# A Flamingo-style megakernel on one core: contexts in pieces of twelve rows, ternary weights beside the last tile's expert rounds, and new orders at both ends

## The chip, the cores and the metric

The kernel runs on one core of a Trainium2 chip. The metric is the device time of one execution in microseconds, as a median of several runs. Times of single instructions come from one profiled execution. The engines are called PE (matrix multiplication; its weight loads are PEld), DVE (vector), ACT (scalar functions), POOL (GpSimd) and SP, which here issues nearly all DMAs.

## The reference

There are 8 batches of 56 tokens with 128 features, and for each batch a context of 1500 rows with 128 features.

```python
x = x + tanh(g_xattn[0]) * L0_xattn(layernorm(x), ctx, ctx)   # 16 heads of 8, softmax over 1500 rows
x = x + tanh(g_ffn[0])   * L0_ffn(layernorm(x))               # 8 experts, the best 2 per token
x = x + tanh(g_xattn[1]) * L1_xattn(layernorm(x), ctx)        # 16 heads of 64, K and V of one head from layernorm(ctx)
x = x + tanh(g_ffn[1])   * L1_ffn(layernorm(x))               # BitLinear, depthwise conv, SiLU, BitLinear
```

L1_xattn normalises each context row by its own mean and variance before one projection to 64 key and 64 value features; a SiLU-gated feed-forward on the tokens is added to it. A BitLinear layer rounds its weights to −1, 0 or 1 after division by their mean magnitude (`weight_quant`), and each token's input to 8 bits after scaling with the token's largest magnitude (`act_quant`).

## The kernel before

**Tiling.** The 448 tokens lie in four tiles of 112 rows (two batches each). Tiles 0 to 2 are called near and tile 3 far: the loops over the experts and the last layer run over the near tiles first and the far tile second. A context's 1500 rows are twelve tiles of 125 rows, or three chunks of 500 columns of its transpose `xT`. `ctxN` and `QS` hold contexts in rows (125 partitions, twelve rows of 128 in each), `xT` the transposed context (128 partitions, 1500 columns).

**Stages.** About 1 to 41 us: layernorm, first queries and keys of context 0. To 218 us: layer 0's attention, one step for each batch. To 298 us: the experts in 16 rounds, `r` = 0 to 7 near and 8 to 15 far. To 336 us: layer 1's first keys and queries. To 584 us: layer 1's attention, eight steps of about 29.5 us. To 613 us: what is left of the feed-forward, first of the near and then of the far tile. The order of each engine's program is written out by hand; engines meet at semaphores only.

**Experts.** In round `r` PE makes the hidden layer (L1877), the next round's inputs (`weighed`, L1719) and, with `down(r - 1)` (L1864), the output of the round before; DVE adds that (L1145, L1147, `moe`), and `down` of a round waits for the sum of the round before it. Between two sums DVE takes pieces of the statistics of contexts 1 to 7, `stats1`: twelve passes (L827) and a thirteenth item of five small steps (L842 to L846) for each context, in the numbers that `STATS_BY_ROUND` gives for each near round. Contexts 2 and 3 are loaded into `ctxN` (L553), 4 to 7 into `QS` (L558); SP issues them in the order 2, 4, 5, 3, 6, 7, then the BitLinear weights `bw` (L574, L575). Each load of context b waits until the statistics of context b − 2 are taken from the buffer (4 and 5 excepted).

**Items.** An item is a piece of work on one chunk of one context that each engine has its own part in. K and V make layer 0's keys (L1559, L743, L1294) and values, M the products whose row maxima (L763) softmax subtracts, R those maxima's transposes. For layer 1, C multiplies four tiles of 125 columns of `xT` as weights with the projection `wkv` (L1566; DVE scales the rows, L753, in the set-up, ACT in the attention loop), and T transposes the resulting keys (L1553). There are 24 C items of eight matmuls: 9 for contexts 0 to 2 in the set-up, 15 in the loop. `xT`'s columns and `ctxN`'s rows must follow the same order, since DVE's statistics belong to a C item's rows.

**First queries.** 16 heads, `query(h)` on PE (L1942), each followed by its split into high and low halves on ACT and DVE (L1227), `negate` (L1948) and M products (L1577). Before the queries stand, on DVE, `weight_means` (L866), `weight_scales` (L871, L872) and `ternary` (L877 to L882), the BitLinear weights' rounding; on PE the means' sum (L1931).

**End.** `sums` (L1655) adds the probabilities over rows with a matmul by ones, after DVE and POOL have summed the tiles. Then `hidden_back` (L1690), `hidden_maximum` (L1028), `hidden_scale` (L1034 to L1037), `hidden_rounded` (L1041 and its clip L1042), `hidden_whole` (ACT, L1339), `hidden_again` (L1700), copies on ACT (L1525, L1529) and `lin2` (L1711) bring the second BitLinear; the far tile's convolution (L995 to L1009 on DVE) stands between.

Of the kernel before, what the change touches and what calls it, by code (L numbers as in the profile page):

```python
# [27 lines left out]
RT = 2 * S  # L28
# [26 lines left out]
STATS_BY_ROUND = (8, 15, 15, 11, 9, 10, 14, 9)  # L55
# [4 lines left out]
FAR_OUT, FAR_Z, FAR_LOGITS, DISPATCH, BIAS = 0, 2, 3, 4, 5  # L60
CONTEXT0_IN, T0_BANKS = (7, 8, 9), (5, 2, 3)
# [137 lines left out]
def build(nc, t, out):  # L199
    ctx = ExitStack()  # L200
    with ctx:
# [177 lines left out]
        def stats_context(b):  # L379
# [10 lines left out]
        wqs = sb("wqs", [128, 8])  # L390

# [9 lines left out]
            hq_clipped hq_ready hq_tr identb_ready lin1_done lin2_done logit_ready  # L401
# [20 lines left out]
        ctx_h = t["ctx_1024"].rearrange("b (t p) d -> b p t d", t=NT)  # L422
# [174 lines left out]
        def _(pool):  # L597
# [93 lines left out]
        def _(v):  # L691
# [176 lines left out]
            def weight_scales():  # L868

                v.wait_ge(E["wmean_done"], 1)  # L870
                link(nc.vector.tensor_scalar(wqs[:, 2:4], bank[1][:, 0:2], 1.0 / (D * FF), EPS, ALU.mult, ALU.max), "wmean_read")  # L871
                link(nc.vector.reciprocal(wqs[:, 4:6], wqs[:, 2:4]))  # L872
# [157 lines left out]
            def hidden_scale(part):  # L1030
# [5 lines left out]
                link(nc.vector.tensor_scalar(sc, sc, 0.5, None, ALU.mult))  # L1036
                link(nc.vector.tensor_scalar(sm1[0:RT, 23, ts], inv, wqs[0:RT, 6:7], None, ALU.mult))  # L1037

            def hidden_rounded(i):

                link(nc.vector.tensor_scalar(h2[:, i], hidden_rows(i), sm1[0:RT, 20, i:i + 1], ROUND, ALU.mult, ALU.add))  # L1041
                signal(nc.vector.tensor_scalar(h2[:, i], h2[:, i], ROUND + 127.0, ROUND - 128.0, ALU.min, ALU.max), "hq_clipped")  # L1042
# [9 lines left out]
            def step(A, L, s, par):  # L1052

                for p in range(NH2):
# [41 lines left out]
                    if L.n == 1 and s == B - 1:  # L1096
                        near_tail(p)
                    t_, odd = divmod(p - 3, 2)
                    if L.n == 1 and odd == 0 and t_ >= 1 and (s == B - 1 or t_ not in ADDED_BY_POOL):
                        add_tile(nc.vector, v, A, s, 1, t_)  # L1100

# [27 lines left out]
            for c in range(NCH):  # L1129
                item(A0, L0, "K", c, K1_BANK[c], 1, 1)  # L1130
# [39 lines left out]

            attended(1)
            logits, best, second, winner = routing(1)
            parts = iter([(b, k) for b in range(1, B) for k in range(NT + 1)])
            for r in range(ROUNDS):
# [23 lines left out]
                if r == NE + 1:  # L1198
                    v.wait_ge(E["xw_ready"], NE)
                    normalised(x, z, 3, PARTS[0])  # L1200

# [9 lines left out]
            weight_means()  # L1211
# [5 lines left out]
            weight_scales()  # L1217
            ternary(0)
            ternary(1)
            signal(nc.vector.memset(wqs[:, 7:8], -ROUND))  # L1220
            link(nc.vector.tensor_scalar(wqs[:, 6:7], wqs[:, 3:4], tgates[:, 3:4], None, ALU.mult))
# [18 lines left out]
            add_tile(nc.vector, v, A1, B - 1, 1, NT - 1)  # L1240
# [16 lines left out]
            for i in range(NTT - 1):  # L1257
                hidden_rounded(i)
# [15 lines left out]
        def _(a):  # L1274
# [55 lines left out]
            def conv_tanh(part, c):  # L1330

                a.wait_ge(E["conv_done"], FC * part + c + 1)
                done(nc.scalar.activation(uT(1, c, part), uT(0, c, part), ACT.Tanh, scale=0.5), "conv_tanh")

# [86 lines left out]

            a.wait_ge(k_in, counts["k_in"])
# [3 lines left out]
            item(A0, L0, "K", 1, K0_BANK[1], 0, 0)  # L1426
# [7 lines left out]
            for g in range(4):  # L1434
# [5 lines left out]
                if g == 0:  # L1440
# [589 lines left out]
```

## Time and profile before

| | us |
|---|---|
| median of three runs | 616.14 (614.82 to 616.35) |
| profiled execution | 614.59 |
| its span, first to last instruction | 613.0 |
| PE busy in the span | 543.5 |
| DVE busy | 462.8 |
| ACT busy | 330.2 |
| POOL busy | 205.5 |

The span is what the profile covers; 1.59 us of the profiled execution lie around it. All start times below count from the span's start. A timeline row gives start, duration, engine, line, operation, output and inputs, the shape and how often; square brackets hold the idle time of the engine just before and what ended it. Rows that begin with the same engine and line follow each other in the program.

### The profile page before, as it was taken

The page shows a single profiled execution, that of the slowest core. Times are in us where ns is not written, and L with a number is a line of the kernel's source. Part 1 is how long each engine was busy: PE and PEld are TensorE (multiplying, and loading weights), DVE is VectorE, ACT ScalarE, POOL GpSimd, SP SyncE. Part 2 cuts the span into 40 slices and gives each one's busy share as a digit, 9 for nine tenths or more (in the row PEclk, how much of TensorE's full clock was granted, in tenths as well). Part 3 has the DMA queues.
Part 4 walks back from the last instruction along what each step waited for, and adds up shares of the span by engine and source line. Part 5 has one row for each costly group of instructions (what it writes and reads, how often), then busy time and mean ns, then how long its engine had stood idle before and what let it go on. Part 6 is the DMA issues. An engine that isn't in the chain of part 4 may idle for free.

```text
span 613.0 us, 12162 instructions
## 1 busy us (share of the span) xinstructions
PE 543.5 (89%) x4450; PEld 322.0 (53%) x4450; DVE 462.8 (76%) x1047; ACT 330.2 (54%) x724; POOL 205.5 (34%) x245
## 2 busy tenths in 40 slices
PE   4778899999999897789988999999999999899844
PEld 2336566677677676669943334443444353355333
DVE  4877778878875755767488697978888888656896
ACT  2435677776775875344535563646464645343414
POOL 1400000000000146443000747575757667544500
PEclk9879999999999999798979999999999999999885
DMA  5341513744668233043410000201100000000000
GB/s 142 81 120 33 134 56 79 196 121 77 192 166 180 84 101 101 27 112 91 110 63 0 2 14 0 65 17 47 46 19 0 14 1 14 1 2 0 1 1 15
DMA packets 40498, 38.63 MB, mean 63 GB/s; under 512 B 16784, under 2 KB 32504, under 8 KB 40440
## 3 DMA queue, kind: packets, MB, share of 16 engines
q1 hardware_dynamic: 40440, 37.87, 23.4%
q8 instruction: 35, 0.57, 0.4%
q14 instruction: 23, 0.19, 0.1%
HBM read 26.42 MB, written 0.23 MB: 43 GB/s over the span
## 4 chain that ended last, share of the span: by engine, by line
PE 44%; DVE 11%; DMA 2%; ACT 1%; issue 1%; POOL 0%; DVEq 0%; POOLq 0%; ACTq 0%
PE bank L1644 12%; PE bank L1614 6%; PE bank L1577 5%; PE bank L1616 5%; PE bank L1566 3%; DVE mxc L763 3%; PE bank L1864 2%; PE bank L1942 2%; DMA QS<-in_ctx 2%; PE bank L1979 1%; PE bank L1877 1%; DVE rsum L806 1%; PE bank L1655 1%; DVE st L827 1%; PE bank L1553 1%
## 5 line engine op out<-in xcount | busy, mean ns | idle before, releaser
L763 DVE TENSOR_REDUCE mxc<-bank 128x1 f32<-128x500 f32 x336 | 213.8, 667 | 70.1 <-PE bank L1577 67.1
L1380 ACT ACTIVATE P<-bank 125x448 f32<-125x448 f32 x240 | 122.4, 546 | 62.4 <-PE bank L1616 41.4
L435 POOL TENSOR_TENSOR partial<-w,partial 125x448 f32<-125x448 f32 x69 | 80.2, 1184 | 15.4 <-ACT w L1380 12.5
L654 POOL TENSOR_TENSOR MB<-mx,mmask 128x224 bf16<-128x224 f32 x16 | 9.6, 600 | 222.8 <-DVE mx L769 188.4
L1609 PE MATMUL bank<-QS,KS 128*128 128x224 bf16 x384 | 66.5, 265 | 4.6 <-ACT P L1380 3.1
L1614 PE MATMUL bank<-QS,KS 128*128 128x448 bf16 x192 | 68.5, 357 | 0.9 <-ACT QB L1308 0.9
L1616 PE MATMUL bank<-QB,KS 128*128 128x448 bf16 x192 | 68.0, 354 | 0.0
L1577 PE MATMUL bank<-KS,QS 128*128 128x500 bf16 x168 | 62.4, 379 | 4.4 <-DVE mxc L763 4.4
L1380 ACT ACTIVATE w<-bank 125x448 f32<-125x448 f32 x96 | 49.7, 546 | 28.2 <-PE bank L1616 27.2
L435 POOL TENSOR_TENSOR partial<-P,partial 125x448 f32<-125x448 f32 x39 | 48.5, 1250 | 4.0 <-ACT P L1380 2.6
L1609 PEld LDWEIGHTS bank<-QS,KS 128*128 128x128 bf16 x384 | 32.9, 100 | 29.3 <-ACT P L1380 10.1
L1864 PE MATMUL bank<-w,O 128*112 128x128 f32 x256 | 34.4, 293 | 11.6 <-DVE moe L1147 11.6
L1644 PE MATMUL bank<-P,values 125*64 125x448 f32 x192 | 43.1, 556 | 0.0
L1644 PE MATMUL bank<-w,values 125*64 125x448 f32 x192 | 42.6, 548 | 0.6 <-ACT w L1380 0.6
L1614 PEld LDWEIGHTS bank<-QS,KS 128*128 128x128 bf16 x192 | 18.8, 98 | 42.7 <-issue 21.4
L1577 PE MATMUL bank<-halves,QB 128*128 128x500 bf16 x84 | 32.5, 398 | 7.6 <-DVE mxc L763 7.1
L1632 PE MATMUL bank<-P,values 125*32 125x168 f32 (+1 forms) x1152 | 38.8, 263 | 0.0
L1864 PEld LDWEIGHTS bank<-w,O 128*112 128x112 f32 x256 | 32.2, 194 | 12.4 <-DVE moe L1147 12.4
L1577 PE MATMUL bank<-partial,QB 128*128 128x500 bf16 x84 | 32.0, 391 | 4.0 <-DVE mxc L763 4.0
L1632 PEld LDWEIGHTS bank<-P,values 125*32 125x32 f32 x1152 | 29.7, 109 | 10.2 <-issue 4.1
L1559 PE MATMUL bank<-xT,wkT 128*128 128x500 f32 x48 | 27.7, 662 | 7.3 <-DMA xT<-in_ctxT 7.3
L1461 ACT ACTIVATE O<-bank,b 128x336 f32<-128x336 f32 (+1 forms) x64 | 25.2, 448 | 16.2 <-PE bank L1877 15.8
(214 smaller groups left out, 918.9 us busy)
## 6 DMA issues: line engine op xcount, KB each, us to landing
xT<-in_ctxT SPq DMA_DIRECT2D x16, 750.0 KB, 4.4
KS<-halves SPq DMA_DIRECT2D x48, 93.8 KB, 2.7
KS<-partial SPq DMA_DIRECT2D x32, 93.8 KB, 2.4
ctxN<-in_ctx SPq DMA_DIRECT2D x4, 750.0 KB
QS<-in_ctx SPq DMA_DIRECT2D x4, 750.0 KB
w<-in_L_ffn_w SPq DMA_DIRECT2D x2, 1024.0 KB
KS<-O SPq DMA_DIRECT2D x16, 93.8 KB, 2.2
KS<-KS SPq DMA_DIRECT2D x8, 187.5 KB, 2.5
```

The costliest lines, as they stand in the source:

```text
L435: unit.tensor_tensor(SP[:, half, :], a, other, ALU.add).then_inc(A[f"sum{half}"], 1)
L763: nc.vector.tensor_reduce(mxc[:, rt * NCH + j:rt * NCH + j + 1], bank[(c + par) % 2][:, 0:CH], AX.X, ALU.max)\
L1380: nc.scalar.activation(probabilities(L, k), score_bank[k % RING_S][0:KT, 0:HALF], ACT.Exp, scale=scale)\
L1461: done(nc.scalar.activation(hT[:, r % 2, c, ts.start * RT:ts.stop * RT], bank[2 + c][:, 0:n], ACT.Relu, bias=b1[:, e, c:c + 1]), "hidden_r ...
L1559: nc.tensor.matmul(side_bank(bk, kind, par)[:, 0:CH], wkT[:], xT[:, par, c * CH:c * CH + CH], start=True, stop=True).then_inc(A["kproj"], 1)
L1577: nc.tensor.matmul(bank[(c + par) % 2][:, 0:CH], (QM if L.n == 0 else QS)[:, bass.ds(b, 1), rows].rearrange("p o n -> p (o n)"), khi[par][ ...
L1609: last = nc.tensor.matmul(dst[:, j * 224:j * 224 + 224], KS[:, par, g, keys], QS[:, bass.ds(b, 1), g * 224:g * 224 + 224].rearrange("p o n ...
L1614: nc.tensor.matmul(dst[:, 0:HALF], main_keys(b)[:, keys], QS[:, bass.ds(b, 1), cols].rearrange("p o n -> p (o n)"), start=True, stop=False)
L1616: last = nc.tensor.matmul(dst[:, 0:HALF], low_keys(b)[:, keys], QB[:, bass.ds(b, 1), cols].rearrange("p o n -> p (o n)"), start=False, sto ...
L1632: last = nc.tensor.matmul(acc_bank[par][32 * g:32 * g + 32, lo:lo + n_], VS0[:, par, t_, g, first:first + 32], probabilities(L, 2 * t_ + h ...
L1644: last = nc.tensor.matmul(acc_bank[par][rows, 0:n_], KV[:, 1 + b % 3, t_, :], p, start=(t_ == 0), stop=(t_ == NT - 1), tile_position=(0, L ...
L1864: last = nc.tensor.matmul(bank[6][0:RT, k * 128:k * 128 + 128], hT[:, r % 2, c, i * RT:i * RT + RT], w2[:, e, c, :], start=(k == 0 and c = ...
```

## The change

**Context rows.** `ctx_h` now gives each of the 125 partitions twelve neighbouring rows (6144 B in a row) where it gave rows 125 apart (twelve pieces of 512 B). C items therefore read every twelfth column of `xT` as weights; V items, of layer 0, still read neighbours.

**Statistics.** Context 1's thirteen pieces stand ahead of `attended(1)`, the last of attention's sums on DVE, and the near rounds share the other 78.

**Ternary weights.** `weight_means` goes to round 8, the means' matmul, the scales and the first ternary matrix to round 10, the second to round 12. The first query no longer waits for the means to be read; the far dispatch's transposes do. The transposes of context 1's keys no longer wait for DVE to read context 2's C rows (only the last one waits for the first of these), and the first M item does.

**Start.** The clearing of QM follows the layernorm; ACT loads its table with an exponential of one column ahead of the first key; the order of keys K and queries q is K0, tokens, q0, K1, q1, K2, q2, q3. Context 1's keys are made after M items 4, 8 and 11 (10, 13 and 16 before), and their low halves on DVE after 8, 11 and 14 (after all M items before).

**End.** The last tile's probabilities are summed by four more matmuls on PE in place of DVE and POOL's additions; `add_tile` stands ahead of `near_tail` in the last step. The first pass of `hidden_rounded` for tiles 0 to 2 goes from DVE to ACT, behind the far convolution's tanh, and DVE only clips; the far `hidden_whole` stands ahead of the copies of the near tiles on ACT, and the far `hidden_again` ahead of the near `lin2` on PE.

```diff
-STATS_BY_ROUND = (8, 15, 15, 11, 9, 10, 14, 9)
+STATS_AHEAD, STATS_BY_ROUND = NT + 1, (9, 11, 11, 9, 9, 10, 11, 8)
+K1_AT, K1_LOW_AT = (4, 8, 11), (8, 11, 14)
+MEANS_AT = 8
...
-        ctx_h = t["ctx_1024"].rearrange("b (t p) d -> b p t d", t=NT)
+        ctx_h = t["ctx_1024"].rearrange("b (p t) d -> b p t d", t=NT)
...
-                sum_tiles(s, MAX_ROWS_TILE, NT)
+                sum_tiles(s, MAX_ROWS_TILE, NT - (s == B - 1))
...
-            signal(nc.vector.memset(QM[:].rearrange("p b n -> p (b n)").bitcast(fp32), 0.0), "qm_zero")
             v.wait_ge(x_in, counts["x_in"])
             layernorm(x, z, 0)
+            signal(nc.vector.memset(QM[:].rearrange("p b n -> p (b n)").bitcast(fp32), 0.0), "qm_zero")
...
+            def hidden_clipped(i):
+
+                if i < NTT - 1:
+                    v.wait_ge(E["hq_rounded"], i + 1)
                 signal(nc.vector.tensor_scalar(h2[:, i], h2[:, i], ROUND + 127.0, ROUND - 128.0, ALU.min, ALU.max), "hq_clipped")
...
-            for c in range(2):
-                item(A0, L0, "K", c, K0_BANK[c], 0, 0)
+            item(A0, L0, "K", 0, K0_BANK[0], 0, 0)
             v.wait_ge(w_in, counts["w_in"])
             stack_queries(0)
+            item(A0, L0, "K", 1, K0_BANK[1], 0, 0)
+            stack_queries(1)
             item(A0, L0, "K", 2, K0_BANK[2], 0, 0)
-            stack_queries(1)
             stack_queries(2)
             for c in range(L0.nmax):
                 if c == NCH:
                     stack_queries(3)
                 item(A0, L0, "M", c, None, 0, 0)
-            for c in range(NCH):
-                item(A0, L0, "K", c, K1_BANK[c], 1, 1)
+                if c in K1_LOW_AT:
+                    k = K1_LOW_AT.index(c)
+                    item(A0, L0, "K", k, K1_BANK[k], 1, 1)
...
+            parts = iter([(b, k) for b in range(1, B) for k in range(NT + 1)])
+            for _ in range(STATS_AHEAD):
+                stats1(*next(parts))
             attended(1)
             logits, best, second, winner = routing(1)
-            parts = iter([(b, k) for b in range(1, B) for k in range(NT + 1)])
...
+                if r == MEANS_AT:
+                    weight_means()
+                elif r == MEANS_AT + 2:
+                    weight_scales()
+                    ternary(0)
+                elif r == MEANS_AT + 4:
+                    ternary(1)
...
-            weight_means()
...
-            weight_scales()
-            ternary(0)
-            ternary(1)
...
-            for i in range(NTT - 1):
-                hidden_rounded(i)
...
+            hidden_clipped(0)
             hidden_maximum(NTT - 1)
             hidden_scale(1)
+            hidden_clipped(1)
+            hidden_clipped(2)
             hidden_rounded(NTT - 1)
...
+            for i in range(NTT - 1):
+                hidden_rounded(i)
             hidden_whole(0)
+            hidden_whole(1)
             for k in range(2):
...
-            hidden_whole(1)
...
+                    in_order, by_rows = xT[:, par].rearrange("d (t p) -> d t p", t=NT), xT[:, par].rearrange("d (p t) -> d t p", t=NT)
                     for k in range(TPC):
-                        kk = (c * TPC + k) * KT
-                        last = nc.tensor.matmul(side_bank(bk, kind, par)[0:KT, k * 128:k * 128 + 128], xT[:, par, kk:kk + KT],
+                        last = nc.tensor.matmul(side_bank(bk, kind, par)[0:KT, k * 128:k * 128 + 128],
+                                                (in_order if kind == "V" else by_rows)[:, c * TPC + k],
                                                 wvT[:] if kind == "V" else wkv[:], start=True, stop=True)
...
+                if final:
+                    need(pe, A["exps"], NH2 * B)
+                    for g in range(2):
+                        last = nc.tensor.matmul(bank[7][64 * g:64 * g + 64, 0:HALF], ones[0:KT, 0:64],
+                                                probabilities(L1, 2 * NT - 2 + g),
+                                                start=False, stop=True, tile_position=(0, 64 * g), skip_group_check=True)
...
                     if part == 0:
                         pe.wait_ge(E["logit_ready"], 2)
                     else:
-                        pe.wait_ge(A1["v_ready"], NCH)
+                        pe.wait_ge(E["wmean_read"], 1)
...
+                if r == MEANS_AT + 2:
+                    pe.wait_ge(A1["v_ready"], NCH)
+                    pe.wait_ge(E["wabs_ready"], 2)
+                    done(nc.tensor.matmul(bank[7][:, 0:2], ones[:], wqs[:, 0:2], start=True, stop=True), "wmean_done")
...
-            pe.wait_ge(A1["v_ready"], 3 * NCH)
             for c in range(NCH):
+                if c == NCH - 1:
+                    pe.wait_ge(A1["v_ready"], 2 * NCH + 1)
                 item(A1, L1, "T", c, T1_SECOND[c], None, 1, 1)
-            pe.wait_ge(E["wabs_ready"], 2)
-            done(nc.tensor.matmul(bank[1][:, 0:2], ones[:], wqs[:, 0:2], start=True, stop=True), "wmean_done")
...
-            pe.wait_ge(E["wmean_read"], 1)
...
+                    if c == 0:
+                        pe.wait_ge(A1["v_ready"], 3 * NCH)
...
             hidden_again(0)
+            hidden_again(1)
             lin2(0)
-            hidden_again(1)
             lin2(1)
```

## Rows read from the trace of the kernel before

**Rows 1.** The page, part 1: busy us, share of the span and instructions of engines.

```profile
PE 543.5 (89%) x4450; PEld 322.0 (53%) x4450; DVE 462.8 (76%) x1047; ACT 330.2 (54%) x724; POOL 205.5 (34%) x245
```

**Rows 2.** Timeline of PE, near rounds: start, duration, instruction, count, idle time before, releaser.

```profile
230.25 2.79 PE L1864 MATMUL bank<-w,O 128*112 128x128 f32 x24
...
235.54 2.79 PE L1864 MATMUL bank<-w,O 128*112 128x128 f32 x24
...
249.18 4.85 PE L1864 MATMUL bank<-w,O 128*112 128x128 f32 x24 [8.10 <-DVE moe L1147]
...
269.02 2.87 PE L1864 MATMUL bank<-w,O 128*112 128x128 f32 x24 [0.75 <-DVE moe L1147]
...
275.99 4.38 PE L1864 MATMUL bank<-w,O 128*112 128x128 f32 x24 [2.24 <-DVE moe L1147]
```

**Rows 3.** Timeline of DVE, near rounds, where the contexts' loads are waited for.

```profile
245.91 2.44 DVE L827 BATCH_NORM_STATS2 st<-ctxN 125x6 f32<-125x128 f32 x12 [7.54 <-DMA ctxN<-in_ctx]
...
265.33 0.68 DVE L827 BATCH_NORM_STATS2 st<-QS 125x6 f32<-125x128 f32 x3 [2.50 <-DMA QS<-in_ctx]
...
274.30 0.87 DVE L827 BATCH_NORM_STATS2 st<-QS 125x6 f32<-125x128 f32 x4 [1.81 <-DMA QS<-in_ctx]
```

**Rows 4.** Windows: busy time by engine, then granted clock, DMA share, GB/s.

```profile
225.00:230.00 5.00, 5.00 (x36) 4.21 (x35) 2.92 (x13) 3.18 (x8) 3.11 (x8) 1.00 0.36 99
...
314.00:316.00 2.00, 2.00 (x5) 0.73 (x3) 1.85 (x6) 0.59 (x2) 0.00 (x0) 0.50 0.99 366
```

**Rows 5.** Timeline of PE, layer 1's first queries.

```profile
312.49 1.64 PE L1942 MATMUL bank<-zT,wq 128*128 128x392 f32 x2 [0.85 <-DVE wqs L871]
...
318.25 0.82 PE L1942 MATMUL bank<-zT,wq 128*128 128x392 f32 x2
...
332.15 0.82 PE L1942 MATMUL bank<-zT,wq 128*128 128x392 f32 x2
```

**Rows 6.** Timeline of SP's queue: issues of the contexts' and BitLinear weights' loads.

```profile
213.99 0.28 SPq L553 DMA_DIRECT2D ctxN<-in_ctx  x1
216.40 10.76 SPq L558 DMA_DIRECT2D QS<-in_ctx  x2
230.09 4.92 SPq L553 DMA_DIRECT2D ctxN<-in_ctx  x1
...
269.61 0.44 SPq L575 DMA_DIRECT2D bw<-in_bw2T  x1
```

**Rows 7.** Timeline of DVE, a far round's sum and the ternary weights.

```profile
292.78 0.35 DVE L1147 SCALAR_TENSOR_TENSOR moe<-bank,sm,moe 112x128 f32<-112x128 f32 x1 [1.68 <-PE bank L1864]
...
309.84 1.26 DVE L866 TENSOR_REDUCE wqs<-bw 128x1 f32<-128x512 f32 x2
...
312.47 0.48 DVE L877 TENSOR_SCALAR bw<-bw,wqs 128x512 f32<-128x512 f32 x1
...
314.96 0.43 DVE L882 TENSOR_SCALAR bw2t<-bw 128x512 bf16<-128x512 f32 x1
```

**Rows 8.** Timeline of DVE, start.

```profile
30.62 1.85 DVE L763 TENSOR_REDUCE mxc<-bank 128x1 f32<-128x500 f32 x3 [1.40 <-PE bank L1577]
...
37.60 2.02 DVE L743 SCALAR_TENSOR_TENSOR O<-bank,bk,partial 128x500 bf16<-128x500 f32 x3
```

**Rows 9.** Timelines of PE, DVE and ACT, end (one row each).

```profile
585.10 0.97 PE L1655 MATMUL bank<-partial,ones 125*64 125x448 f32 x4 [1.06 <-DVE partial L435]
...
597.42 0.75 DVE L1041 TENSOR_SCALAR ctxN<-bank,sm 112x512 f32<-112x512 f32 x1
...
603.03 1.93 ACT L1339 ACTIVATE QS<-ctxN,wqs 112x512 bf16<-112x512 f32 x3
```

**Rows 10.** Lines L842, L843, L1566: ns min/median/max, first to last start us, shapes.

```profile
L842 DVE TENSOR_TENSOR partial<-st x8: 179/180/216, 214.0 to 277.7; 125x12 f32<-125x12 f32 x8
...
L843 DVE TENSOR_TENSOR partial<-partial x8: 171/172/173, 214.2 to 277.9; 125x12 f32<-125x12 f32 x8
...
L1566 PEld LDWEIGHTS bank<-wkv,xT x192: 183/188/335, 271.6 to 499.9; 128*125 128x125 f32 x192
```

More of the change, by code:

```diff
@@ L390, in build @@
         wqs = sb("wqs", [128, 8])
+        table_row = sb("table_row", [128, 1])
+        round_column = sb("round_column", [128, 1])
         k_in, w_in, v_in, moe_in = sem("k_in"), sem("w_in"), sem("v_in"), sem("moe_in")
@@ L870, in weight_scales @@
                 v.wait_ge(E["wmean_done"], 1)
-                link(nc.vector.tensor_scalar(wqs[:, 2:4], bank[1][:, 0:2], 1.0 / (D * FF), EPS, ALU.mult, ALU.max), "wmean_read")
+                link(nc.vector.tensor_scalar(wqs[:, 2:4], bank[7][:, 0:2], 1.0 / (D * FF), EPS, ALU.mult, ALU.max), "wmean_read")
                 link(nc.vector.reciprocal(wqs[:, 4:6], wqs[:, 2:4]))
@@ L1095, in step @@
                         gate(GATE_AT.index((s, p - 1)))
-                    if L.n == 1 and s == B - 1:
-                        near_tail(p)
                     t_, odd = divmod(p - 3, 2)
@@ L1100, in step @@
                         add_tile(nc.vector, v, A, s, 1, t_)
+                    if L.n == 1 and s == B - 1:
+                        near_tail(p)
             def prepare(A, L, places):
@@ L1200, in _ @@
                     normalised(x, z, 3, PARTS[0])
+                if r == MEANS_AT:
[5 more added lines that the diff above has]
+                    ternary(1)
+                elif r == MEANS_AT + 5:
+                    signal(nc.vector.memset(wqs[:, 7:8], -ROUND))
+                    signal(nc.vector.memset(round_column[:], ROUND))
+                    link(nc.vector.tensor_scalar(wqs[:, 6:7], wqs[:, 3:4], tgates[:, 3:4], None, ALU.mult))
             for c in range(NCH):
@@ L1333, in conv_tanh, with hidden_rounded @@
                 done(nc.scalar.activation(uT(1, c, part), uT(0, c, part), ACT.Tanh, scale=0.5), "conv_tanh")
+            def hidden_rounded(i):
+                a.wait_ge(E["hidden_scaled"], 1)
+                done(nc.scalar.activation(h2[:, i], hidden_rows(i), ACT.Identity, bias=round_column[0:RT], scale=sm1[0:RT, 20, i:i + 1]),
+                     "hq_rounded")
             def hidden_whole(part):
@@ L1420, in prepare @@
                         item(A, L, kind, c, bk, b, b)
+            a.wait_ge(fill, filled["half"])
+            nc.scalar.activation(table_row[:], powers[:, 0, 0:1], ACT.Exp)
             a.wait_ge(k_in, counts["k_in"])
@@ L1439, in _ @@
                 done(nc.scalar.activation(q0(g), q0_bank[g][:, 0:TOK], ACT.Identity, bias=bq0[:, g:g + 1]), "q0_hi")
-                if g == 0:
-                    item(A0, L0, "K", 2, K0_BANK[2], 0, 0)
-                else:
+                if g < 2:
+                    item(A0, L0, "K", g + 1, K0_BANK[g + 1], 0, 0)
+                if g > 0:
                     mask(g - 1)
@@ L1651, in sums @@
                 A = A1
+                final = isinstance(b, int) and b == B - 1
                 for half in range(2):
-                    need(pe, A[f"sum{half}"], (NT - 1) * (b + 1))
+                    need(pe, A[f"sum{half}"], (NT - 1) * (b + 1) - final)
                 for g in range(2):
                     last = nc.tensor.matmul(bank[7][64 * g:64 * g + 64, 0:HALF], ones[0:KT, 0:64], SP[:, g, :],
-                                            start=True, stop=True, tile_position=(0, 64 * g), skip_group_check=True)
+                                            start=True, stop=not final, tile_position=(0, 64 * g), skip_group_check=True)
+                if final:
[4 more added lines that the diff above has]
+                                                start=False, stop=True, tile_position=(0, 64 * g), skip_group_check=True)
                 last.then_inc(A["sums_mm"], 1)
@@ L1815, in _ @@
                                       start=True, stop=True), "q0_proj")
-                if g == 0:
-                    item(A0, L0, "K", 2, K0_BANK[2], None, 0, 0)
+                if g < 2:
+                    item(A0, L0, "K", g + 1, K0_BANK[g + 1], None, 0, 0)
             pe.wait_ge(v_in, counts["v_in"])
@@ L1826, in _ @@
                 item(A0, L0, "M", c, None, None, 0, 0)
[L1827 to L1828 removed]
+                if c in K1_AT:
                     pe.wait_ge(E["q0_lo"], 4)
+                    k = K1_AT.index(c)
                     item(A0, L0, "K", k, K1_BANK[k], None, 1, 1)
```

15 lines of the change are left out of this document (4 added, 11 removed).

## The prediction, made before the change was run

> **What bounds the kernel now.** I began with the busy shares of the page: PE is busy 89% of the span and nothing else comes near [rows 1]. So a saving counts where PE stands idle or runs at the lower clock, or where it is spared work. The engine timelines name three such places, and the change touches each.
>
> *The contexts' statistics.* Next to tiles 0 to 2's expert rounds, VectorE (DVE) takes the LayerNorm statistics of contexts 1 to 7. An undisturbed round is 5.29 us of PE work, from the `down` at 230.25 to the one at 235.54 [rows 2]. Then PE stands 8.10 us ahead of the `down` at 249.18, released by DVE's sum `moe`; and DVE, whose order is fixed, had stood 7.54 us for the load of context 3 until 245.91 [rows 2, 3]. Two more stalls of DVE for loads (2.50 and 1.81 us) lead to PE's wait of 2.24 us ahead of the round's last `down` at 275.99 [rows 2, 3]. After each long wait the clock is lower: the two `down`s take 4.85 and 4.38 us in place of 2.79 [rows 2].
>
> *The way to layer 1's queries.* The first `query` waits 0.85 us for DVE to read the weight means, the only use of that wait being the order of bank 1, and PE's granted clock is 0.50, the 1.2 GHz level, still at 314 to 316; from 318.25 to 332.15 twelve queries with their maxima take 13.90 us, 1.158 us each [rows 4, 5].
>
> *Both ends.* The start is a chain of row maxima on DVE that waits for PE's M products; the end is the far tile's chain, in which PE waits for DVE and ACT. Between them lies layer 1's attention, 250 us in which PE hardly waits; the change moves nothing there except how C items read their weights.
>
> **Part by part.** All sums are made in the profiled execution, 614.59 us with a span of 613.0 (1.59 us around it); the median of the runs is 616.14, so 1.55 us are added at the end.
>
> *1. Loads in larger pieces.* The loads move 99 GB/s at a DMA share of 0.36, while the transposed context, whose partitions are one run of 6000 B, moves 366 GB/s at 0.99 [rows 4]. Per unit of share that is 275 against 370 GB/s. A partition's twelve rows now lie in one run of 6144 B in place of twelve of 512 B. If the share stays (still 125 partitions) and each engine works as in the other load, the rate is 0.36 × 370 = 133 GB/s and a context of 768,000 B takes 5.8 us in place of 7.76. Bounds: no faster (7.76), or as the transposed one (768,000 B at 366 GB/s: 2.1 us) if all engines take part. I take 5.8, since the nearest row is the same load with the same partitions.
> The Trainium skill, "DMA: Bandwidth & Descriptors", section "Why a DMA increments its semaphore by 16 and not by 1", says that the engines of a transfer are the largest number up to 16 that divides the slowest dimension, which for 125 is 5. The share of 0.36 [rows 4] agrees with about that, and by this rule the case of all engines falls away.
> The queue's order is context 2 (issued at 213.99), 4 and 5 (from 216.40), then 3 (230.09) [rows 6]. Context 1's statistics now stand ahead of attention's last sums, so the request for 3 comes earlier, but it lies behind 4 and 5 in any case. Four loads from 214 on end at 245.9 before, which is 4 × 7.76 and a lead of about 1 us; with 5.8 they end at 214 + 1 + 23.2, near 239, and I take 240 for 245.9, the bounds being 224 and 245.9.
> PE then: context 3 is wanted a round sooner, as the new round sizes ask for seven of its twelve pieces ahead of the second round's sum. Before, that sum let PE go 3.27 us after the landing (249.18 against 245.91); five pieces fewer spare 5/12 of 2.44, so the third `down` goes at 240 + 2.3 = 242.3, again after a wait and at the lower clock. From such a `down` to the eighth it took four rounds and 26.81 us, of which 0.75 and 2.24 were waits [rows 2]; without these and with one more round of 5.29 it is 29.1, so the eighth goes at 271.4. At full length (2.79 in place of 4.38) it ends 6.2 us earlier than before. Contexts 6 and 7, whose loads wait for buffers that DVE frees, may cost a part of their old stalls; I take **5.0 us gained**, bounds 0.6 (the loads take as long as now) and 14 (no load late: of 8.10, 0.75, 2.24 and the two `down`s' 2.06 and 1.59 over 2.79, together 14.7).
>
> *2. Ternary weights beside the far tile's rounds.* This adds to DVE: 1.26 us of weight means, six passes from 312.47 to 314.96 of 0.43 to 0.49 each, and small scale steps, 4.7 us in all [rows 7]; and one small matmul to PE. In the far rounds DVE waits for PE (1.68 us ahead of the sum at 292.78 [rows 7]), so most of it is covered. Queued behind each piece is the next round's sum, for which PE's next `down` waits. The weights' loads, the last of which is issued at 269.61 [rows 6], have some 13 us until then. A piece of 1.26 or 1.9 us ahead of a sum with less idle time makes PE late by the rest. The dispatch's transposes also wait for the means to be read now. I take **0.9 us lost**, bounds 0 and 3.5 (three quarters of 4.7 uncovered).
>
> *3. First queries.* Without the means' wait and with the transposes of context 1 no longer behind context 2's C rows, the first query follows the end of those C rows, near 310.0, in place of 312.49, and DVE is free of the ternary passes (until 315.4 [rows 7]) for the maxima. If the clock holds, 15 queries at 1.158 from 310.0 put the last at 327.4, against 332.15 [rows 5]: **4.8 us gained**. If PE still falls to 0.50 for the first ones, only the 2.5 us of the start are gained. DVE's own work behind it (21 maxima and 8 subtractions, about 17 us) then starts at 311 and ends near 328.5, so it doesn't bind much earlier; bounds 2.5 and 5.5.
>
> *4. Start.* Moving the 3.04 us clearing of QM, the early table load and the new order of K and queries is set against M's start, which waits for the last value products and the masked queries. PE has no long wait ahead of it, so I give them nothing. The low halves of context 1 (2.02 us after the maxima at 37.60) move into the maxima's chain, of which one wait for PE was 1.40 us [rows 8]; at 37.60 they were next to POOL's mask. So 2.02 against 1.40 and what shorter waits leave, with one mask of queries moved behind another K: **0.3 us lost**, bounds 0.8 gained and 1.5 lost.
>
> *5. End.* PE's wait of 1.06 us for the last tile's sum goes, for four more matmuls of the same shape (four take 0.97) [rows 9]: about 0.4 gained. DVE's rounding passes of the near tiles, from 597.42 on, no longer stand ahead of the far tile's convolution, which then starts when PE and ACT bring it, about 1.4 us earlier (two of the three pairs of passes, of which the first takes 0.75 [rows 9], lie behind the moment when the convolution's first product is there). But ACT gets three passes of some 0.7 us ahead of `hidden_whole` (1.93 us at 603.03 [rows 9]), about 2.1 us, DVE keeps three clips, and the copies of the near tiles' hidden rows, for which the near lin2 waits, now stand behind the far `hidden_whole` on ACT. The tiles' sums ahead of `near_tail` in the last step are the same instructions in another order: nothing, within 0.5. The sum is **0.4 us lost**, bounds 1.5 gained and 1.2 lost.
>
> *6. C items read every twelfth column.* The 192 loads of these weights take 188 ns now, from columns in a row [rows 10]; they will take theirs 48 B apart. No row shows PE doing that. The nearest is a DVE step on two operands at 24 B, 180 ns, against 172 for the same form on neighbours [rows 10]: 0.6 ns for each of its 12 elements. By that a load of 125 columns costs 75 ns more; the lower bound is nothing. Between them I take 0: both of that step's operands are strided and their arrays differ, so its 8 ns is an upper bound for the stride, and a load already takes 188/125 = 1.5 ns a column, more than twice the 0.6 in question. The other end is a rival.
> The Trainium skill, "Advanced Engine Details and Errata", section "SBUF Cachelines", speaks against the change: a line has 16 bytes, and an access pattern that hits each line once is slower. No row here shows it for PE; by that rule the rival c below decides, and the time would be nearer 620.6 than 608.0.
>
> *Sum*: 5.0 − 0.9 + 4.8 − 0.3 − 0.4 = 8.2, so 614.59 − 8.2 + 1.55 = **608.0** rounded. Its own range by the bounds, not all at once, is 603 to 613.
>
> **Rivals.**
> *a. The loads go on all engines.* Then context 3 lands near 224 and no load is late: 14 in place of 5.0, 599. Against it stands the share of 0.36, which hangs on 125 partitions [rows 4].
> *b. The loads are no faster*, as their engines, not their pieces, set the rate: 0.6 in place of 5.0, 612.4. For it: 512-byte pieces already keep these engines busy. That is also the case in which the change doesn't do what it says.
> *c. Slower: strided weights cost.* At 75 ns a load, and the 24 loads of context 0 hidden in the far rounds' waits [rows 2], 168 × 75 ns = 12.6 us, most of it in the attention loop where PE has no room: 620.6. It decides over the forecast from 8.2 / 168, 49 ns a load. For it: PE is the bound, so nothing hides it. Against it: 188 ns for 125 columns leaves each column some time.
>
> **Chances.** Forecast 0.48, a 0.12, b 0.13, c 0.27. A measurement of this kernel can tell about 0.3%, 1.8 us: faster means under 614.3, slower over 618.0. The forecast gives 0.45 to faster and 0.03 to the same; a 0.12 faster; b 0.09 faster, 0.03 the same, 0.01 slower; c 0.02 faster, 0.05 the same, 0.20 slower (its price may be any from 0 to 75 ns). Sums: 0.68, 0.11, 0.21. The range from 601 to 621 leaves out a, and little of c.
>
> **What would show it.** Right: DVE's wait for context 3 ends near 240 and the eighth near `down` goes near 272; queries follow each other at 1.16 us from some 10 us after the far rounds' end, at granted clock 1.00; C's weight loads stay at 188 ns and a step of the attention loop at its old length. Wrong: weight loads near 260 ns (c), context DMA share near 1 (a) or still 99 GB/s (b); PE waits for `moe` in the far rounds of over 1 us (part 2); the maxima's chain at the start longer by 2 us (part 4); `hidden_whole` on ACT later than 603 less the gains ahead of it (part 5).

## The result, and the profile after

The changed kernel takes 631.98 us (median of four runs, 631.1 to 632.58) against 615.74 for the kernel before: 1.0284 times as long, with a 95% interval of 1.0253 to 1.0315. The forecast was 608.0, faster. Its profiled execution has a span of 630.0 us, 17.0 more than before.

The engines' busy shares, from the page of the changed kernel:

```profile
PE 566.6 (90%) x4454; PEld 348.3 (55%) x4454; DVE 457.9 (73%) x1044; ACT 333.5 (53%) x728; POOL 205.0 (33%) x244
```

Against [rows 1] PE is busy 23.1 us longer with four more instructions, and its weight loads 26.3 us longer. So the time is in PE's work, and the view by source line says in which: the line that holds the V items (`wvT`) and the C items (`wkv`), ns min/median/max, first to last start, shapes:

```profile
L1593 PEld LDWEIGHTS bank<-wvT,xT x192: 187/188/198, 16.7 to 195.1; 128*125 128x125 f32 x192
...
L1593 PEld LDWEIGHTS bank<-wkv,xT x192: 335/366/367, 268.4 to 516.5; 128*125 128x125 f32 x192
```

Both forms load the same shape from the same buffer. The V items still read neighbouring columns and take 188 ns, which is what the C items took in [rows 10]; the C items now read every twelfth, 366 ns. The timeline of PE shows what it costs. Here are the third, seventh, eighth and last `down`, a block of eight and one of 24 C matmuls, and the first and last query:

```profile
241.68 4.91 PE L1898 MATMUL bank<-w,O 128*112 128x128 f32 x24 [6.67 <-DVE moe L1158]
...
265.85 2.78 PE L1898 MATMUL bank<-w,O 128*112 128x128 f32 x24
268.47 2.27 PE L1593 MATMUL bank<-wkv,xT 128*125 128x128 f32 x8
...
271.55 2.78 PE L1898 MATMUL bank<-w,O 128*112 128x128 f32 x24
...
293.31 1.13 PE L1898 MATMUL bank<-w,O 128*112 128x128 f32 x8 [0.51 <-DVE moe L1158]
...
295.23 6.49 PE L1593 MATMUL bank<-wkv,xT 128*125 128x128 f32 x24
...
313.01 0.90 PE L1979 MATMUL bank<-zT,wq 128*128 128x392 f32 x2 [0.64 <-DVE P L1234]
...
329.98 0.82 PE L1979 MATMUL bank<-zT,wq 128*128 128x392 f32 x2
```

Twenty-four C matmuls take 6.49 us. With neighbouring columns they take 2.80 (shown with the first experiment), so a load costs PE (6.49 − 2.80)/24 = 0.154 us more. The other steps of the forecast are in the same rows: the third `down` starts at 241.68 (forecast 242.3), the eighth at 271.55 (forecast 271.4) and is of full length, and 15 queries take 329.98 − 313.01 = 16.97 us, 1.131 each (forecast 1.158).

The loads themselves are as forecast. A window of the near rounds (busy times, then granted clock, DMA share and GB/s) and DVE's wait for context 3:

```profile
225.00:230.00 5.00, 5.00 (x35) 4.21 (x35) 4.69 (x23) 3.17 (x9) 3.81 (x10) 1.00 0.31 130
```

```profile
239.41 1.45 DVE L831 BATCH_NORM_STATS2 st<-ctxN 125x6 f32<-125x128 f32 x7 [9.18 <-DMA ctxN<-in_ctx]
```

130 GB/s against 99 [rows 4], where 133 was forecast; context 3 lands at 239.4, where 240 was, against 245.91 [rows 3]. The share of 0.31 is near 5 of 16 engines, and rival a is out. It agrees with the rule of the Trainium skill, "DMA: Bandwidth & Descriptors", section "Why a DMA increments its semaphore by 16 and not by 1", that the prediction set beside it.

The end, from ACT, PE and DVE of the changed kernel (where [rows 9] has 603.03 for the first `hidden_whole` of the near tiles):

```profile
617.69 2.10 ACT L1356 ACTIVATE ctxN<-bank,round_column,sm 112x512 f32<-112x512 f32 x3
619.68 0.72 ACT L1363 ACTIVATE QS<-ctxN,wqs 112x512 bf16<-112x512 f32 x1
620.90 2.18 ACT L1363 ACTIVATE QS<-ctxN,wqs 112x512 bf16<-112x512 f32 x3 [0.50 <-DVE ctxN L1052]
623.07 1.34 ACT L1553 COPY QB<-bank 128x672 bf16<-128x672 bf16 x2
```

```profile
600.66 0.92 PE L1684 MATMUL bank<-partial,ones 125*64 125x448 f32 x4
601.41 0.92 PE L1689 MATMUL bank<-w,ones 125*64 125x448 f32 x4
...
613.20 0.42 PE L1710 MATMUL bank<-ident,moe 112*128 112x112 f32 x1 [5.75 <-DVE moe L988]
...
624.46 1.95 PE L1746 MATMUL bank<-bw2t,QB 128*112 128x128 bf16 x16 [0.50 <-ACT QB L1553]
```

Both `lin2` blocks now run at the very end, behind ACT's seven passes and the copies after them, and the last addition on DVE follows them as one:

```profile
626.03 1.13 DVE L1059 SCALAR_TENSOR_TENSOR x<-bank,sm,x 112x128 f32<-112x128 f32 x4 [3.71 <-PE bank L1746]
```

**Where the 17 us are.** The table cuts each profiled span at five starts of PE: the first `down` of the near rounds, the last `down` of the far rounds, the first transpose of attention's maxima (L1587 before, L1615 after), the last sums (L1655, L1684) and the far tokens' transpose (L1675, L1710). Each entry is the difference of two such starts.

| us | before | after | after, neighbouring columns (e1) | before, fast loads alone (e4) |
|---|---|---|---|---|
| start to first near `down` | 225.1 | 224.4 | 226.7 | 224.8 |
| near and far rounds | 72.3 | 68.9 | 66.4 | 62.7 |
| to layer 1's attention | 38.5 | 40.5 | 33.4 | 36.9 |
| attention loop | 249.2 | 266.9 | 247.5 | 249.7 |
| sums to the far tokens | 12.4 | 12.5 | 12.5 | 12.4 |
| far tokens to the end | 15.5 | 16.8 | 16.7 | 15.5 |

The loop alone is 17.7 us longer than before, and 19.4 longer than in e1: 120 of the 192 loads lie in it, and 120 × 0.154 = 18.5. (Where the columns are neighbours, in the kernel before and in e1, e2, e4 and e9 to e12, this stage took 247.5 to 250.9 us, so one profile tells it to a few us only.) The matmuls of these 120 loads, in the loop alone, first in the change and then in e1, give the same price by their median, 427 − 273 = 154 ns:

```profile
L1593 PE MATMUL bank<-wkv,xT x120: 341/427/528, 375.2 to 516.6; 128*125 128x128 f32 x120
```

```profile
L1593 PE MATMUL bank<-wkv,xT x120: 272/273/375, 367.5 to 491.5; 128*125 128x128 f32 x120
```

### The profile page after: what moved, and what is told of

Same layout as the page of the kernel before. It is cut to its first block, busy times and chain, and to the rows that moved or that the text cites. A ratio compares the mean times of both kernels' runs of the same rounds, so it can differ in the third digit from the quotient of the medians.

```text
span 630.0 us, 12166 instructions
## 1 busy us (share of the span) xinstructions
PE 566.6 (90%) x4454; PEld 348.3 (55%) x4454; DVE 457.9 (73%) x1044; ACT 333.5 (53%) x728; POOL 205.0 (33%) x244
## 4 chain that ended last, share of the span: by engine, by line
PE 74%; DVE 14%; issue 4%; ACT 4%; DMA 3%; SPq 0%; POOL 0%; DVEq 0%; ACTq 0%; POOLq 0%
PE bank L1672 12%; PE bank L1593 11%; PE bank L1605 9%; DVE mxc L767 7%; PE bank L1642 6%; PE bank L1660 5%; PE bank L1644 5%; PE bank L1637 5%; PE bank L1898 4%; PE bank L1586 3%; DMA ctxN<-in_ctx 3%; PE bank L1911 2%; ACT P L1404 2%; PE bank L1979 2%; PE bank L2017 1%
## 5 line engine op out<-in xcount | busy, mean ns | idle before, releaser
L1593 PE MATMUL bank<-wkv,xT 128*125 128x128 f32 x192 | 53.5, 425 | 0.0
L1593 PEld LDWEIGHTS bank<-wkv,xT 128*125 128x125 f32 x192 | 52.0, 363 | 2.3 <-DVE rsum L810 1.4
L1898 PE MATMUL bank<-w,O 128*112 128x128 f32 x256 | 32.9, 285 | 7.4 <-DVE moe L1158 7.4
L1898 PEld LDWEIGHTS bank<-w,O 128*112 128x112 f32 x256 | 30.9, 187 | 8.1 <-DVE moe L1158 8.0
```

Of the source, the lines that this page charges most:

```text
L1593: last = nc.tensor.matmul(side_bank(bk, kind, par)[0:KT, k * 128:k * 128 + 128], (in_order if kind == "V" else by_rows)[:, c * TPC + k], w ...
L1898: last = nc.tensor.matmul(bank[6][0:RT, k * 128:k * 128 + 128], hT[:, r % 2, c, i * RT:i * RT + RT], w2[:, e, c, :], start=(k == 0 and c = ...
```

## The experiments

**One and two: the layout undone in two ways.** In e1 the transposed context is permuted in the layout of the kernel's input, ahead of the launch and so outside the measured time, so that contexts come in pieces of twelve rows *and* C items read neighbours. In e2 both are as before.

```diff
 e1
-    arrays["ctxT"] = np.ascontiguousarray(arrays["ctx_1024"].transpose(0, 2, 1))
+    arrays["ctxT"] = np.ascontiguousarray(arrays["ctx_1024"].reshape(B, KT, NT, D).transpose(0, 3, 2, 1).reshape(B, D, NK))
...
-    (in_order if kind == "V" else by_rows)[:, c * TPC + k],
+    in_order[:, c * TPC + k],
 e2
-        ctx_h = t["ctx_1024"].rearrange("b (p t) d -> b p t d", t=NT)
+        ctx_h = t["ctx_1024"].rearrange("b (t p) d -> b p t d", t=NT)
...
-    (in_order if kind == "V" else by_rows)[:, c * TPC + k],
+    in_order[:, c * TPC + k],
```

> The change with its columns of the transposed context permuted ahead of the launch, so that column t*125+p is row 12p+t: contexts still come in pieces of twelve rows, and C items read neighbouring columns as weights. Theory 1 (the strided weight loads cost 154 ns each, from 24 C matmuls in 6.49 us against 2.80): their cost goes whole, about 17.7 us in the attention loop and 9 ahead of it; 632.0 - 27 = 605 (602 to 608), weight loads at 188 ns. Theory 2 (the loads are longer but hidden, and the attention loop is late for another part of the change): loads at 188 ns, yet the time stays within 5 us of 632.

> The change with the contexts' layout of before (twelve pieces of 512 B for each partition, neighbouring columns as weights), all else as changed. Theory 1: as the run with permuted columns, but loads at 99 GB/s, so context 3 lands near 245 in place of 239: 605 + 5 = 610. Theory 2: within 5 us of 632, as the layout is not what costs.

Measured: e1 604.82 us, 0.9843 of before (0.9816 to 0.9871); e2 614.6, 1.0007 (0.9992 to 1.0022). Theory 2 is out in both. Theory 1 holds in e1, and the cost of the strided reads is 632.0 − 604.8 = 27.2 us (27.1 by the ratios). In e2 its 610 was missed by 4.6 us: the loads, which it priced at 5, are worth 614.6 − 604.8 = 9.8 us with the new round sizes, and with the old layout all the other edits together are worth nothing. Cut as in the table above, e2 gains 5.1 us on the way to attention (33.4) and loses 2.3 in the rounds (74.6), 1.2 at the end (16.7) and 2.0 ahead of the first near `down` (227.1), where its granted clock fell (see the last section). The rows of e1 that stand for the price, by line and in the timeline of PE:

```profile
L1593 PEld LDWEIGHTS bank<-wkv,xT x192: 183/188/189, 269.2 to 491.4; 128*125 128x125 f32 x192
```

```profile
242.31 5.13 PE L1898 MATMUL bank<-w,O 128*112 128x128 f32 x24 [5.03 <-DVE moe L1158]
...
295.00 2.80 PE L1593 MATMUL bank<-wkv,xT 128*125 128x128 f32 x24
```

**Three and four: the layout alone, on the kernel before.** e3 has pieces of twelve rows with strided C items, e4 pieces of twelve rows with permuted columns; nothing else is changed.

```diff
 e3
-        ctx_h = t["ctx_1024"].rearrange("b (t p) d -> b p t d", t=NT)
+        ctx_h = t["ctx_1024"].rearrange("b (p t) d -> b p t d", t=NT)
...
+                        by_rows = xT[:, par].rearrange("d (p t) -> d t p", t=NT)
...
-                        ... xT[:, par, kk:kk + KT],
+                        ... xT[:, par, kk:kk + KT] if kind == "V" else by_rows[:, c * TPC + k],
 e4
-        ctx_h = t["ctx_1024"].rearrange("b (t p) d -> b p t d", t=NT)
+        ctx_h = t["ctx_1024"].rearrange("b (p t) d -> b p t d", t=NT)
...
-    arrays["ctxT"] = np.ascontiguousarray(arrays["ctx_1024"].transpose(0, 2, 1))
+    arrays["ctxT"] = np.ascontiguousarray(arrays["ctx_1024"].reshape(B, KT, NT, D).transpose(0, 3, 2, 1).reshape(B, D, NK))
```

> The kernel before with the pieces of twelve rows alone, C items reading every twelfth column. Theory 1: 192 longer loads at 154 ns, some of them beside waits, 27 us lost, and some 5 gained by faster loads: 615.7 + 22 = 638 (634 to 643). Theory 2: 611 to 616.

> The kernel before with pieces of twelve rows and permuted columns, so that weights are neighbours: the faster loads alone. If the loads are worth the 5.0 us of the prediction without the new round sizes too: 610.7. If the old round sizes already stand where the landing no longer decides: 614 to 616.

Measured: e3 631.05 us, 1.0271 (1.0236 to 1.0305), 7 us under the value of theory 1 and 3 under its range; e4 604.08, 0.9826 (0.98 to 0.9853), 10.3 us less than before and twice the 5.0 that I gave the loads. The strided reads cost 631.05 − 604.08 = 27.0 us here too, so the miss in e3 is the loads' worth, 10 and not 5, and some 1.3 us in the time of before that it was added to (615.7, and 614.39 beside e3). The whole result of the change, and of its undoing in e1, is the context layout: e3 equals the change within 1 us, e4 equals e1.

Why the loads are worth twice the forecast, from PE and DVE of e4 (the line numbers are those of before):

```profile
235.21 2.79 PE L1864 MATMUL bank<-w,O 128*112 128x128 f32 x24
...
242.98 2.87 PE L1864 MATMUL bank<-w,O 128*112 128x128 f32 x24 [2.22 <-DVE moe L1147]
...
266.03 2.87 PE L1864 MATMUL bank<-w,O 128*112 128x128 f32 x24 [0.79 <-DVE moe L1147]
```

```profile
239.72 2.44 DVE L827 BATCH_NORM_STATS2 st<-ctxN 125x6 f32<-125x128 f32 x12 [1.68 <-DMA ctxN<-in_ctx]
```

Context 3 lands at 239.7, as in the changed kernel. But the round sizes of before ask for it one round later, ahead of the fourth `down`, so DVE waits 1.68 us for it and not 9.18, PE 2.22 and not 6.67, and both `down`s that ran at 1.2 GHz before (4.85 and 4.38 us, [rows 2]) take 2.87. The eighth starts at 266.03, 9.96 before that of [rows 2]. By the stages 9.6 us are gained in the rounds. Another 1.6 lie on the way to attention (38.5 and 36.9), where this is the first query:

```profile
302.52 0.90 PE L1942 MATMUL bank<-zT,wq 128*128 128x392 f32 x2 [0.95 <-DVE wqs L871]
```

PE waits as long for the means as in [rows 5] (0.95 and 0.85 us), yet this query takes 0.90 us where it took 1.64, at a granted clock of 1.00 where it was 0.50. Why the clock held here stays open.

**Five to eight: what a column's step costs.** The rows are dealt in groups so that a partition holds 2, 3, 4 or 6 neighbouring rows of each group; pieces are 1024 to 3072 B, and C items read every second to sixth column. All other edits of the change are kept. In the cut, STEP stands for 2, 3, 4 or 6; the two loads into `ctxN` and `QS` are grouped in the same way.

```diff
-        ctx_h = t["ctx_1024"].rearrange("b (p t) d -> b p t d", t=NT)
+        ctx_h = t["ctx_1024"].rearrange("b (g p t) d -> b p g t d", p=KT, t=STEP)
...
-    xT[:, par].rearrange("d (p t) -> d t p", t=NT)
+    xT[:, par].rearrange("d (g p t) -> d g t p", p=KT, t=STEP)
...
-    by_rows[:, c * TPC + k]
+    by_rows[:, (c * TPC + k) // STEP, (c * TPC + k) % STEP]
```

> The change with six groups of 250 rows, two neighbouring rows to a partition in each (pieces of 1024 B), so that C items read every second column (8 B apart). Theory A (a load pays for each new 16-byte line; the Trainium skill, "Advanced Engine Details and Errata", SBUF Cachelines): two columns to a line, load 188 ns, time near 606 if pieces of 1024 B load as fast as those of 6144 B, up to 614 if as slow as those of 512 B. Theory B (any step over one costs the same): 366 ns, 632. Theory C (in proportion to the step): about 204 ns, 607 to 616.

> The same with four groups and every third column (12 B apart, pieces of 1536 B). Theory A: three lines for four columns, a load between 188 and 366 ns. Theory B: 366 ns. Theory C: about 220 ns.

> The same with three groups and every fourth column (16 B apart, pieces of 2048 B). Theory A: a line for each column, the whole price, 366 ns, near 632. Theory B: 366 ns. Theory C: about 237 ns, near 613.

> The same with two groups and every sixth column (24 B apart, pieces of 3072 B). Theories A and B: 366 ns, near 632. Theory C: about 269 ns, near 618.

Measured: 611.0 us at step 2 (0.9957 of before, 0.9938 to 0.9975), and in one run each 617.5 at step 3, 625.93 at step 4, 624.68 at step 6. The weight loads by line, one row from each kernel.

Step 2:

```profile
L1593 PEld LDWEIGHTS bank<-wkv,xT x192: 191/194/198, 272.5 to 496.8; 128*125 128x125 f32 x192
```

Step 3:

```profile
L1593 PEld LDWEIGHTS bank<-wkv,xT x192: 247/258/261, 271.1 to 502.6; 128*125 128x125 f32 x192
```

Step 4:

```profile
L1593 PEld LDWEIGHTS bank<-wkv,xT x192: 302/325/327, 270.4 to 512.3; 128*125 128x125 f32 x192
```

Step 6:

```profile
L1593 PEld LDWEIGHTS bank<-wkv,xT x192: 291/312/316, 269.0 to 509.7; 128*125 128x125 f32 x192
```

Theory B falls at once (194 ns at step 2), and theory C with it: the rise is 6, 70 and 137 ns at steps 2, 3 and 4, and 124 at step 6. Theory A has the order right up to one new line for each column, which is step 4, with 194, 258 and 325 ns. That order agrees with the section of the Trainium skill that theory A names. From step 4 on theory A said 366 for all, and 325, 312 and 366 ns at 16, 24 and 48 B aren't one price. What makes 48 B dearer than 24 stays open; no further run was made for it.

**Nine to twelve: the other edits one by one**, all with fast loads and neighbouring columns. e9 is e1 with the round sizes of before. e10 also has the far tile's second BitLinear as before. e11 goes the other way: e4 plus only the ternary weights' new place and the earlier queries. e12 is e11 with the last tile's sums by PE (and, with them, the changed order of `add_tile` and `near_tail` in the last step), and so differs from e10 only by the start. In the cut, `final` switches on PE's four more matmuls.

```diff
 e9, against e1
-STATS_AHEAD, STATS_BY_ROUND = NT + 1, (9, 11, 11, 9, 9, 10, 11, 8)
+STATS_BY_ROUND = (8, 15, 15, 11, 9, 10, 14, 9)
...
-            for _ in range(STATS_AHEAD):
-                stats1(*next(parts))
 e10, against e9: on DVE, ACT and PE
+            for i in range(NTT - 1):
+                hidden_rounded(i)
...
-            for i in range(NTT - 1):
-                hidden_rounded(i)
             hidden_whole(0)
-            hidden_whole(1)
...
+            hidden_whole(1)
...
-            hidden_again(1)
             lin2(0)
+            hidden_again(1)
             lin2(1)
 e12, against e11
-                sum_tiles(s, MAX_ROWS_TILE, NT)
+                sum_tiles(s, MAX_ROWS_TILE, NT - (s == B - 1))
...
-                final = False
+                final = isinstance(b, int) and b == B - 1
...
-                    need(pe, A[f"sum{half}"], (NT - 1) * (b + 1))
+                    need(pe, A[f"sum{half}"], (NT - 1) * (b + 1) - final)
```

> The change with permuted columns (contiguous weights, fast loads), and the statistics' round sizes of before: no thirteen pieces ahead, (8, 15, 15, 11, 9, 10, 14, 9). Theory P (parts read off the traces add up): the new sizes want context 3 one round too early, so that PE waits 5.03 us for moe in place of 2.22 and runs one down at half speed; from the first to the eighth near down 44.5 us become 41.3, so 604.8 - 3.2 = 601.6. Theory Q (what one stage gives, another takes back): 604 to 606.

> As the run with old round sizes, and the far tile's second BitLinear as before: first rounding pass of tiles 0 to 2 on DVE ahead of the convolution, near copies ahead of the far hidden_whole on ACT, near lin2 ahead of the far hidden_again on PE; the last sums stay on PE. Theory P: from the far tokens' transpose to the end of the span 15.5 in place of 16.7 us, so 1.2 less: 600.4. Theory Q: 601.6 unchanged, as the copy out or POOL ends last anyway.

> The kernel before with permuted columns and faster loads, plus only the ternary weights beside the far rounds and the earlier first queries; start, round sizes and end as before. Theory P: 3.5 us of the way to attention gained, 0.5 lost in the far rounds: 604.1 - 3.0 = 601.1. Theory Q: 604.

> The same with the last tile's sums by PE too. Theory P: 1.06 us of waiting less, four more matmuls: 0.3 to 0.6 us less, 600.6; it differs from the run with old round sizes and old far end by the start alone, which should be worth 0 to 0.9 us. Theory Q: no difference.

| | us | ratio to before, 95% | rounds | to attention | far tokens to the end |
|---|---|---|---|---|---|
| e1 | 604.82 | 0.9843 (0.9816 to 0.9871) | 66.4 | 33.4 | 16.7 |
| e9 | 601.02 | 0.9797 (0.9776 to 0.9818) | 62.7 | 33.4 | 16.8 |
| e10 | 599.33 | 0.977 (0.9748 to 0.9792) | 63.6 | 33.4 | 15.5 |
| e11 | 600.34 | 0.9783 (0.9758 to 0.9807) | 62.5 | 33.4 | 15.5 |
| e12 | 599.15 | 0.978 (0.9742 to 0.9819) | 63.8 | 33.4 | 15.5 |

The stages are cut as in the table above. Theory P holds to within 1.5 us in all four; theory Q is out in e9, e10 and e11 and undecided in e12. The new round sizes lose 3.8 us by the medians (604.82 and 601.02), 2.8 by the ratios and 3.7 in the rounds' stage. The new order of the far tile loses 1.7 by the medians, whose intervals overlap, and 1.3 by the stage, which took 16.7 or 16.8 us in each kernel of these tables with the new order and 15.5 in each with the old. The earlier queries are worth 36.9 − 33.4 = 3.5 in their stage, where e4's still wait for the means. From the eighth `down` to the last of the far rounds e4 takes 21.4 us (266.03 to 287.42) and e11 22.3 (263.93 to 286.25), so the ternary weights lose 0.9; the net of the two is 2.6, as by the ratios of e4 and e11 (3.7 by the medians). PE's sums and the start show 1.2 and 0.2 us by medians whose intervals overlap, so these two aren't settled by them. The end of e10, from PE, shows the order that e9 lacks:

```profile
591.22 1.30 PE L1724 MATMUL bank<-identb,QS 112*128 112x112 bf16 x12 [0.89 <-ACT QS L1354]
593.38 1.53 PE L1735 MATMUL bank<-bw2t,QB 128*112 128x128 bf16 x12 [0.87 <-ACT QB L1541]
594.71 0.58 PE L1724 MATMUL bank<-identb,QS 112*128 112x112 bf16 x4
595.91 0.67 PE L1735 MATMUL bank<-bw2t,QB 128*112 128x128 bf16 x4 [0.62 <-ACT QB L1545]
```

Here the near `lin2` of twelve matmuls runs 10 us after the far tokens' transpose at 583.73, beside the far tile's last steps, and only four matmuls stand at the end. In the changed kernel all sixteen start 11.3 us after it (624.46 − 613.20).

e10 and e12 are faster than both kernels: 2.2 to 2.3% under the one before and 33 us under the change.

## Why the prediction was wrong, step by step

- **The step that failed is part 6, the C items' columns.** It took 0 between 0 and 75 ns, by a DVE row at a step of 24 B, on the ground that 1.5 ns a column already leaves a strided read some room. Measured: PE pays 0.154 us for each load at 48 B, twice the upper bound and 27 us in all. (8 ns over 12 elements is 0.67 ns, so the bound should have read 83 ns; that changes nothing.) The row was of another engine, of 12 elements and of another step, and its 8 ns were no bound for PE at all. The rival c had the mechanism, the place and the side right. It was priced at 12.6 us and came to 27; its point of decision, 49 ns a load, was passed three times over. Its count of loads came out, 168 × 0.154 = 25.9; its price of a load, taken from the same DVE row, did not, and so the stated range ended at 621. The page of the Trainium skill that was weighed there ("Advanced Engine Details and Errata", SBUF Cachelines) pointed the right way, and I let the 8 ns of a small DVE step speak louder.
- **Part 1, the loads, was right in its rate and landing and wrong in its worth.** 130 GB/s and 239.4 us against 133 and 240 (its own lead and rate give 238.2), and the eighth `down` at 271.55 against 271.4. With the new round sizes this `down` ends 6.0 us sooner than before (274.33 and 280.37), as the working said (6.2); the part of it that was held back for contexts 6 and 7 wasn't lost. But the 5.0 are one figure for two edits of opposite sign. The loads alone are worth 10.3 us with the old sizes (e4) and 9.8 with the new ones (e1 against e2). The new sizes ask for context 3 a round sooner, and that takes some 3 to 4 us back (e1 against e9). The prediction saw the sooner demand, but didn't set it against the old sizes with the new landing. Rivals a and b are out.
- **Part 2, ternary weights beside the far rounds**: 0.9 lost was forecast. From the eighth `down` to the last one of the far rounds it is 22.3 us in e11, where the ternary weights lie there, and 21.4 in e4, which has the same round sizes and not this edit: 0.9 lost. (In e1, with the new sizes, it is 21.9, from 271.18 to 293.08.)
- **Part 3, first queries**: the sum came out, 38.5 − 33.4 = 5.1 us in e1's stage (4.8 forecast), where the columns are neighbours; in the change a query takes 1.131 us. But 1.6 of it are the clock, which held in e4 too, without this edit; the edit adds 3.5 to that. In the changed kernel itself 48 strided loads at 0.154, 7.4 us, swallow it.
- **Part 4, start**: 0.3 lost was forecast, and the runs don't settle it. The changed kernel's first `down` comes 0.7 sooner, and e12 against e10, the start alone, can't tell 0.2 us. In e1 and e2 the same `down` comes 1.6 and 2.0 later, at a lower clock just ahead of it (last section).
- **Part 5, end**: 0.4 lost was forecast as 0.4 gained by the sums and 0.8 lost behind them. Measured are about 1.2 gained by e12's sums (not settled) and 1.3 to 1.7 lost by the far tile's order. The place of the loss is the one that was named, ACT's passes ahead of `hidden_whole` and the near copies behind it; which of these edits costs how much was not separated. The 0.4 for the sums didn't follow from its rows, as a wait of 1.06 against matmuls of 0.97 leaves 0.1.
- **The sum without part 6** was 8.2 us gained; e1, which is the change without it, gains 9.6 (604.82 against 614.39 in its own comparison). That nearness is partly luck: the loads brought twice what part 1 gave, and the round sizes, which it didn't price by themselves, took some 3 to 4 us of it back.

## What to carry to other kernels

When a layout is turned so that transfers run in longer pieces, look for the reader whose access is turned with it. If that reader loads weights on the engine that bounds the kernel, its price is multiplied by every load, and a row of another engine is no bound for it. A permutation of the stored input, where the order of rows is free (softmax doesn't mind it), gave the long pieces and the neighbouring columns at once. A schedule that was fitted around a late transfer should be measured again with the transfer alone made fast: here the old round sizes beat the new ones by 3.7 us in their stage.

## What the runs showed of the hardware

- A 125-column float32 weight load takes 188, 194, 258, 325, 312 and 366 ns (medians of e1, e5 to e8 and the change) at column steps of 4, 8, 12, 16, 24 and 48 B. Most of the rise lies between 8 and 16 B; that 24 B is cheaper than 16 and 48 dearer was not expected and is unexplained.
- From 225 to 235 us, while contexts are loaded on 125 partitions, the DMA moves 99, 117, 121, 127, 127 and 130 GB/s with pieces of 512, 1024, 1536, 2048, 3072 and 6144 B (before, e5 to e8 and the change), at a share that stays between 0.36 and 0.32.
- In e1 the granted clock fell to near its 1.2 GHz level at the end of layer 0's attention. In the changed kernel, whose PE waits there are the same 0.74 and 0.93 us, the first near `down` comes 2.3 us sooner. The windows of e1 (busy times, then clock, DMA share, GB/s):

```profile
214.00:216.00 2.00, 0.40 (x3) 0.12 (x2) 0.90 (x6) 2.00 (x7) 0.78 (x1) 1.00 0.18 34
216.00:218.00 2.00, 1.93 (x34) 1.30 (x34) 0.00 (x0) 1.32 (x4) 1.84 (x3) 0.56 0.31 123
218.00:220.00 2.00, 2.00 (x43) 1.43 (x35) 0.00 (x0) 0.44 (x1) 0.68 (x4) 0.59 0.32 132
220.00:222.00 2.00, 2.00 (x19) 1.37 (x12) 1.63 (x6) 0.99 (x2) 0.00 (x0) 1.00 0.31 129
```

It is in the profiles of e2, e5 and e7 as well (0.50, 0.57 and 0.50 at 218 to 220), and not in the other ten, where the clock is 1.00. In these four the first near `down` comes at 226.7 to 227.2, in the other ten at 223.7 to 225.1. All four have the new round sizes, but so have the change, e6 and e8; no run was made for its cause.
